# C's projection moved to another PSUM bank and later in the stage, and the routing broadcasts padded to 128 rows

### What is the reference?

```python
# scan layer, on t of shape (tokens, 64); INNER 128, 16 states
x_conv = silu(x_main @ W_conv + b_conv)
B_proj, C_proj = split(x_conv @ W_bc + b_bc, 2)
dt = softplus(x_conv @ W_dt + b_dt)
h_new = exp(dt * A) * h + dt * B_t * x_t          # over time
y_t = (h_new * C_t).sum(-1)
y = (y * silu(x_gate)) @ W_out + b_out
# experts: E = 8, H = 256
probs = softmax(xt @ Wr + br); top_p, top_idx = top_k(probs, 2)
weights = top_p / top_p.sum()
h = gelu(einsum('end,edh->enh', xe, W1) + b1)     # "first layer"
y = einsum('enh,ehd->end', h, W2) + b2            # "second layer"
out = sum of the two chosen experts' y, times weights
```

### Which lines change?

Two things change. The operands of the routing broadcast (`wT`, `selW`) become 128 rows tall, with rows 32 to 127 zero: `wT` is zeroed once by GpSimd, and the matmul takes all 128 rows. C's projection goes into bank YS instead of XC, and stands behind the last spread and one filler matmul (two before) and in front of the first expert pair; ScalarE copies it out behind the second pair of gelus, ahead of the broadcasts' copies. The router's logits wait for `t1` instead of for C's copy.

```diff
-        selW = sb("selW", [32, EXP, 128], f32r)
+        selW = sb("selW", [128, EXP, 128], f32r)
-        wT = sb("wT", [32, HW], f32r)
+        wT = sb("wT", [128, HW], f32r)
-        selWf, at = within(buf1[0:32], at, [EXP, 2, 64])
+        selWf, at = within(buf1, at, [EXP, 2, 64])
...
+            gp.memset(wT[:, :].bitcast(fp32), 0.0).then_inc(S["k_wt"], 1)
...
-        def act_c(eng, g, p, bank=XC):
+        def act_c(eng, g, p, bank=YS):
...
         def act_wt(eng, g):
...
-            a_.activation(wT[:, :], P[0:32, XD, 0:HW], ACT.Copy).then_inc(S["wtc"], 1)
+            eng.wait_ge(S["k_wt"], 1)
+            a_.activation(wT[0:32, :], P[0:32, XD, 0:HW], ACT.Copy).then_inc(S["wtc"], 1)
...
                     act_lnF2(eng, prev)
-                if nxt is not None:
-                    act_c(eng, nxt, q)
                 act_decay(eng, i, 11)
...
                 if prev is None:
                     act_dhi(eng, nxt)
+                    act_c(eng, nxt, q, YS)
...
                         if n == 1:
                             act_wt(eng, prev)
+                            if nxt is not None:
+                                act_c(eng, nxt, q, YS)
...
         def pe_sum(eng, g, k):
...
                 since(eng, "yg", g)
                 eng.wait_ge(S["aexp"], NBLK * g + 15)
+                eng.wait_ge(S["cs"], so_far(g, 2))
...
-        def pe_c(eng, g, bank=XC):
-            if bank == XC:
-                eng.wait_ge(S["sg"], g + 1)
+        def pe_c(eng, g, bank=YS):
+            if bank == YS:
+                eng.wait_ge(S["xc"], g + 1)
+                eng.wait_ge(S["aexp"], NBLK * (g - 1) + 15)
             else:
                 eng.wait_ge(S["sp_relu"], g + 1)
-            since(eng, "t1", g - 1)
...
         def pe_router(eng, g):
-            eng.wait_ge(S["cs"], so_far(g, 3))
+            eng.wait_ge(S["t1"], g + 1)
...
         def pe_wb(eng, g, r):
                 eng.wait_ge(S["wtc"], g + 1)
+                eng.wait_ge(S["cs"], so_far(g, 3))
...
                 pe_spread(eng, i, 11)
-                if nxt is not None:
-                    pe_c(eng, nxt)
                 pe_spread(eng, i, 12)
...
                 if prev is not None:
                     eng.wait_ge(S["xl2"], prev + 1)
-                    pe_warm(eng, 2, XB)
+                    pe_warm(eng, 1 if nxt is not None else 2, XB)
+                if nxt is not None:
+                    pe_c(eng, nxt)
+                if prev is not None:
                     pe_pair(eng, prev, 0)
```

More of the change, by code:

```diff
@@ L53 @@
 gn_stat gn_agg gn_avg gn_dev gn_dsq gn_var gn_ln gn_rs gn_out
-k_zero k_ident k_sel k_misc k_selu k_seld k_selw k_mask k_cw1 bbx bbcol
+k_zero k_ident k_sel k_misc k_selu k_seld k_selw k_wt k_mask k_cw1 bbx bbcol
 ht_mm ht_ev mu_ready wrs_ready o_mm c_mm bls_ready c_ev r_add r_ready out_mm out_ev y_mm res_ready
```

### What does the profiler show before the change?

How to read it: one execution, slowest core, us unless ns; L and a number is a source line. 1 busy time by engine, 2 the same in 40 slices (tenths; PEclk the granted TensorE clock), 3 DMA queues, 4 the chain that set the end, 5 groups by cost and what they waited for, 6 DMA issues and landing times. The chain is left out here.

```text
span 398.0 us, 5484 instructions
## 1 busy us (share of the span) xinstructions
PE 329.9 (83%) x1658; PEld 176.3 (44%) x1658; DVE 333.5 (84%) x454; ACT 279.3 (70%) x458; POOL 266.2 (67%) x270
## 2 busy tenths in 40 slices
PE   0596897568899789978998998889879967999694
PEld 0484445233454345434534553445245514555452
DVE  2787466998999999999999999899999989995411
ACT  1002667488978997899789879986997758761572
POOL 8704203897579966995799589958985895593122
PEclk9996999569899999999999899999998998999999
DMA  7770069899799898768975997599658960000000
GB/s 195 215 155 12 0 166 224 219 220 223 198 223 220 195 223 189 160 145 208 210 168 133 211 219 162 134 199 232 165 138 200 230 153 10 2 0 15 1 0 13
DMA packets 21236, 59.52 MB, mean 150 GB/s; under 512 B 4924, under 2 KB 13272, under 8 KB 15320
## 3 DMA queue, kind: packets, MB, share of 16 engines
q1 hardware_dynamic: 20040, 58.34, 63.8%
q10 hardware_dynamic: 1168, 0.84, 0.9%
HBM read 53.93 MB, written 5.24 MB: 149 GB/s over the span
## 5 line engine op out<-in xcount | busy, mean ns | idle before, releaser
L343 POOL TENSOR_TENSOR hs<-hs,Cs 128x1024 f32<-128x1024 f32 x63 | 149.3, 2373 | 41.8 <-DVE hs L772 41.1
L772 DVE TENSOR_TENSOR_SCAN hs<-av,P 128x1024 f32<-128x1024 f32 x64 | 146.3, 2286 | 4.3 <-POOL av L336 1.3
L638 ACT ACTIVATE hb<-P,b1c 128x512 f32<-128x512 f32 x128 | 81.6, 684 | 17.8 <-PE P L1196 15.3
L765 DVE SCALAR_TENSOR_TENSOR P<-P,bbcol,ub 128x1024 f32<-128x1024 f32 x62 | 79.7, 1285 | 2.5 <-DMA ub<-u_scratch 1.2
L1209 PE MATMUL P<-hb,W2s 128*64 128x256 f32 x512 | 68.7, 391 | 0.0
L1195 PE MATMUL P<-X,W1H 128*128 128x512 f32 x128 | 60.4, 472 | 4.6 <-ACT hb L638 3.7
L1196 PE MATMUL P<-X,W1L 128*128 128x512 f32 x128 | 52.5, 410 | 0.0
L581 ACT ACTIVATE av<-P,Aneg 128x510 f32<-128x510 f32 x68 | 44.1, 688 | 9.4 <-PE P L1148 5.7
L355 POOL TENSOR_TENSOR accs<-accs,mes 128x256 f32<-128x256 f32 x56 | 41.0, 733 | 14.1 <-DVE mes L863 9.5
L1209 PEld LDWEIGHTS P<-hb,W2s 128*64 128x64 f32 x512 | 31.3, 136 | 30.6 <-issue 20.7
L863 DVE SCALAR_TENSOR_TENSOR mes<-P,cols,wbs 128x256 f32<-128x256 f32 x64 | 27.3, 468 | 16.0 <-PE P L1209 9.6
(11 more groups left out here) (197 smaller groups left out, 470.9 us busy)
## 6 DMA issues: line engine op xcount, KB each, us to landing
ub<-u_scratch SPq DMA_DIRECT2D x31, 1024.0 KB, 10.9
av<-dt_scratch SPq DMA_DIRECT2D x15, 1024.0 KB, 7.1
dt_scratch<-dts SPq DMA_DIRECT2D x7, 256.0 KB, 2.8
u_scratch<-rl SPq DMA_DIRECT2D x7, 256.0 KB, 2.8
av<-in_L_conv_Wr SPq DMA_DIRECT2D x2, 576.0 KB, 6.7
av<-in_L_conv_Wl SPq DMA_DIRECT2D x2, 576.0 KB, 7.4
res<-in_x SPq DMA_DIRECT2D x4, 256.0 KB, 4.7
hb<-in_L_ffn_W SPq DMA_DIRECT2D x2, 512.0 KB, 5.7
```

What stands on the lines that cost most here:

```text
L343: gp.tensor_tensor(hs[:, at, :, :], hs[:, at, :, :], rep(Cs[:, p, :], 1, 2), ALU.mult).then_inc(S["cm"], 1)
L638: a_.activation(hb[:, r % 4, :], P[:, (XA, XB)[r % 2], :], ACT.Gelu, bias=b1c[:, r:r + 1]).then_inc(S["gl"], 1)
L765: v.scalar_tensor_tensor(out=ring, in0=rep(P[:, BB, :], 1, 2), scalar=bbcol[:, 0:1], in1=ub[:, 2 * n:2 * n + 2, :], op0=ALU.add, op1=ALU.m ...
L772: v.tensor_tensor_scan(hs[:, (SLOTS * g + n) % RING].rearrange("p a t -> p (a t)"), av[:, 2 * n:2 * n + 2, :].rearrange("p a t -> p (a t)" ...
```

### What were the times without the change?

| | |
|---|---|
| median of 3 runs | 400.92 us (400.79 to 401.01) |
| profiled execution | 399.73 us, span 398.0 us |
| TensorE matmul busy | 329.9 us (83%) |
| VectorE busy | 333.5 us (84%) |
| ScalarE busy | 279.3 us (70%) |
| GpSimd busy | 266.2 us (67%) |
| mean granted TensorE clock | 0.952 |

### What did the forecast say?

VectorE was taken to bound the middle stages and TensorE's chain of expert matmuls the tail. Gains of 1.8 + 0.4 + 0.5 + 0.8 = 3.5 us, of which 3.1 was taken, gave 397.8 us, range 396.2 to 400.4.

### What happened to the run time?

The edit hardly moved the run time (-0.48%).

| | before | after |
|---|---|---|
| median of 20 runs each | 400.8 us | 398.9 us |
| lowest and highest | 399.2 to 401.57 | 397.63 to 400.26 |
| profiled execution, its span | 399.73, 398.0 us | 399.5, 397.8 us |
| mean granted TensorE clock, profiled execution | 0.952 | 0.940 |

The ratio is 0.9952, 95% interval 0.994 to 0.9964: 0.5% faster, 1.9 us.

What follows compares the result with a forecast made beforehand.

Steps and rivals of the forecast that it cites:

- the router's wait goes and GpSimd passes the gain on: Middle stages: six VectorE waits for the router's exponential go, 1.8 us; earlier logits give 0.4 us more; GpSimd follows VectorE.
- C's matmul and its copy cost nothing in their new place: Middle stages: C's matmul delays the first expert pair 0.5 to 1 us, its copy takes 0.69 us; priced at zero.
- The halved clock: Ahead of the first expert pair: C's matmul meets it, VectorE waits 0.5 us in six stages, padding saves nothing; 402 us; slower 0.07.
- the change from 32 to 128 rows costs 0.2 us for each pair of broadcasts: Routing broadcasts: if a serialized weight load explains 0.43 against 0.23 us, padding saves 0.2 us with each of four per group.
- Stage 7 0.5 us, the tail 0.8 us: Padding's gain: stage 7's last sums come earlier until they wait for VectorE's product, about 0.5 us; tail 4 x 0.2 = 0.8 us.
- in the middle stages the padding is slack: Middle stages: the 0.2 us the padding saves at each broadcast is slack and adds nothing to the gain.
- The sum: Whole kernel: 1.8 + 0.4 + 0.5 + 0.8 = 3.5 us gained, 3.1 taken, as some turns into waits for GpSimd at the gate.

### Why was the prediction right in its direction and too high in its gain?

The gain has two causes, and a third thing takes part of it back. ScalarE's copy of C no longer stands ahead of the router's matmul, so VectorE no longer waits for the router in six stages: 2.2 to 2.3 us together where the clock stays full (the six stages take 230.2 us instead of 232.5). The padding removes 0.2 us from each pair of routing broadcasts, which shortens the tail from 34.54 to 33.77 us, and stage 7 from 36.84 to 36.38 us where part of that stage runs at half clock. Stretches of TensorE at half clock give back 0.3 to 1.8 us in the six stages, where they catch C's matmul in its new place, up to 0.8 us in stage 7 and up to 1.5 us in the tail. Measured: 400.8 us to 398.9 us.

- **That the router's wait goes and GpSimd passes the gain on** was right. The prediction took 0.3 us of waiting in each of six stages and 0.1 us more for logits that come earlier. With the change and five filler matmuls (their result is read by nothing) in TensorE's idle time ahead of the experts, which held the clock full, the second to fifth stages shrank from 38.76 to 38.34 us, 0.4 us each. VectorE's gate operation, once a stage, didn't turn the gain into new waits: it waits 0.17 to 0.20 us a stage, before and after.
- **That C's matmul and its copy cost nothing in their new place** was the step that failed. It holds at full clock: there no wait followed, and with C's matmul left out in the stages the copy alone cost nothing either. It fails where the half clock catches C's matmul. The reason given was that VectorE collects the expert results over 1 us after they are ready, but the delay is paid elsewhere: the gelus end later, ScalarE comes late to the softplus and the decays, and so to the experts' layer norm of the next stage, for which VectorE now waited 0.37, 0.99 and 0.42 us in three stages. The slack there is measured: ScalarE's softplus must start 3.68 us ahead of the next gate operation. It started 3.81 to 4.13 us ahead in the kernel before, 4.6 us in the changed kernel where C's matmul ran at full clock, and 2.69 to 3.31 us where it ran at half clock.
- **The halved clock** stood in the prediction as the strongest way to a slower kernel (0.5 us in each of six stages), not as a part of the likely case. C's matmul met it in four of six stages in one profile and two of six in another. With that matmul at 1.02 us no wait followed, with 1.91 us one did wherever the stage behind has the same work. It takes both: with the matmul left out, five of six stages still had stretches at half clock and only 0.2 us of waits were left; with the matmul in place and five filler matmuls in the idle time of 1.0 to 1.2 us it took 1.02 us in every stage, the waits were gone and the kernel took 397.42 us against 398.89 us beside it. Of these 1.5 us the profiles place 0.3 in the six stages and 0.6 in stage 7. The prediction didn't see that TensorE would idle longer ahead of the experts (0.64 to 0.70 us before, 0.98 to 1.18 after). Whether the longer idle time brings more half clock is not shown: the kernel before fell to half clock behind the shorter one in three of six stages. The Trainium skill, in "TensorE: Matmul & The Clock Gate", section "What's actually happening", says that throttled is the default and activity releases it, and that the count of slow matmuls of one kernel varies from run to run. The fillers, with which the granted clock was 1.00 in 23 of 24 stages of four profiles, fit the first; the four stages against two agree with the second.
- **That the change from 32 to 128 rows costs 0.2 us for each pair of broadcasts** was right to the hundredth: 0.43 + 0.34 us became 0.34 + 0.23 us. Half of it lies behind the next matmul, which the padding alone, with nothing moved, also showed. The Trainium skill, in the same page's section "LDWEIGHTS (loading the stationary operand)", says that a load over 32 rows takes as long as one over 128, since the columns count; the traces agree (a median of 184 ns for 32 rows, 188 ns for 128). So it isn't the load's length that went but what the switch of row count adds around it; whether that is a load that can't be issued early was not separated.
- **Stage 7 0.5 us, the tail 0.8 us**: with the padding alone the trace gave 0.46 and 0.77 us. The 0.8 us of the tail are there at full clock too (34.57 to 33.74 us). The 0.5 us of stage 7 are not: with 32 rows and the full clock that stage already takes 36.40 us, because the last sums then wait for VectorE's product in either kernel. With the padding alone the median of the time showed nothing (400.56 us, ratio 0.9996, interval 0.996 to 1.0031), as seven of its 12 runs had a lower mean granted clock; the five at the higher one had a median of 398.05 us, against 400.15 us for the runs of the kernel before at that level. Beside C's move with fillers the padding gave 1.3 us (399.19 to 397.85 us). That in the middle stages the padding is slack was right (232.50 and 232.32 us for the six), but there it makes ScalarE's softplus start 0.5 us earlier, and so shortens the waits that the half clock brings (0.41 us with the padding, 1.04 us with C's move and 32 rows, each behind a first such stage).
- **The sum** of 3.5 us was cut to 3.1 for waits at the gate, which didn't come. Where the clock was full on both sides (fillers in the kernel before and in the changed one), the profiles from the first gate on took 303.4 and 300.4 us, 3.1 us less: 2.3 us in the six stages, nothing in stage 7, 0.8 us in the tail. That this equals the 3.1 us of the prediction is luck, as a term that was too high and a cut with the wrong reason cancel. By the medians of the timed runs it was 2.4 us (400.29 to 397.85 us, 12 and 6 runs), and without fillers 1.9 us. The fillers without the change gave 0.8 us of their own (401.09 to 400.29 us, ratio 0.9983, which its interval of 0.9961 to 1.0006 doesn't tell from none).

What stays open is the clock behind the six stages. In the tail the matmuls are the same in all these kernels but for the rows of the broadcasts, and ScalarE loads its table ahead of the second pair while TensorE idles 1.2 to 1.5 us; yet in some profiles the clock drops and in others not. Timelines of TensorE, first with the padding alone, then in the changed kernel:

```profile
373.14 0.50 PE L1197 MATMUL P<-X,W1H 128*128 128x512 f32 x1 [1.49 <-ACT hb L640]
373.48 0.40 PE L1198 MATMUL P<-X,W1L 128*128 128x512 f32 x1
```

```profile
373.89 0.63 PE L1200 MATMUL P<-X,W1H 128*128 128x512 f32 x1 [1.49 <-ACT hb L640]
374.31 0.63 PE L1201 MATMUL P<-X,W1L 128*128 128x512 f32 x1
...
376.15 1.74 PE L1214 MATMUL P<-hb,W2s 128*64 128x256 f32 x8
```

The tail took 33.77 us in the first, 34.74 us in the second and 35.3 us in other profiles with such a stretch. It doesn't always begin behind that idle time: in two profiles it began with the last first-layer matmul of the first pair, and in three others with that pair's second-layer matmuls. Five of the seven profiles with the padding had such a stretch in the tail and one of the four without it, which is too few to call the padding its cause. Which of the two a run gets was not found, nor what makes the spread of 2.6 us over 20 runs of the changed kernel: the kernel before spreads over 2.4 us, and the part ahead of the first gate alone differs by 2.3 us between profiles.

### What carries over to other kernels?

Ask of work that is moved not only what it delays in its new place but also which clock that place has: here the matmul came to stand behind an idle time of TensorE, where the clock was often halved, and cost up to 1 us in the next stage. Idle time of about a microsecond ahead of a chain that counts is cheaply filled with matmuls that nothing reads, if a free bank is there; where the chain had slack, as in the kernel before, that gave no gain clear of the noise. Where a kernel's runs fall into groups by their granted clock, compare them group by group: a median can hide a gain. An engine's slack has to be measured to every later point where another engine waits for it, across the border of the stage, and not just to the first consumer of the work that moves. Small-row matmuls in a stream of 128-row ones can be padded with zero rows at no cost in their own time.

### What did the runs show of the hardware that was not expected?

- An idle time of 1.0 to 1.2 us of TensorE was followed by the half clock on the next long matmul in four of six stages of one profile and in two of six of the next, one of 0.64 to 0.70 us in three of six stages of the kernel before, and an idle time of 1.49 us in the tail by either level. With fillers in that idle time, in four profiles, 23 of 24 stages had a granted clock of 1.00.
- A switch between matmuls over 32 and over 128 rows cost 0.09 us ahead of the next matmul and 0.11 us behind it.
- A small operation of VectorE can be held until GpSimd's ends. Timelines of the kernel before, two stages:

```profile
218.76 1.27 POOL L368 TENSOR_TENSOR X<-xnt,X 64x512 fp32r<-64x512 f32 x1 [0.28 <-DVE X L818]
...
220.29 0.18 DVE L846 TENSOR_TENSOR rt<-rt,rv 128x32 f32<-128x32 f32 x1
```

```profile
334.74 1.26 POOL L368 TENSOR_TENSOR X<-xnt,X 64x512 fp32r<-64x512 f32 x1 [0.23 <-POOL hs L343]
335.58 0.47 DVE L846 TENSOR_TENSOR rt<-rt,rv 128x32 f32<-128x32 f32 x1
```

The same operation on 32 columns takes 0.18 us when it starts behind GpSimd's end (220.03), and 0.47 us when it starts ahead of it: it ends at 336.05, GpSimd at 336.00. In the eleven profiles this operation starts under that GpSimd operation 62 times and never ends sooner than 0.05 us behind its end, with up to 0.52 us for itself; the 26 that start elsewhere take 0.18 to 0.19 us. What holds it was not tested.
